# Reordering the front stage of a fused state-space, attention and quantised feed-forward kernel

### What is the reference?

```python
# state stage: per image 192 rows of 64 complex states
dt = exp(log_dt); A = -exp(inv_A_real) + 1j * A_imag; dtA = A * dt
C = B * x * (exp(dtA) - 1) / A
h = 2 * einsum('chn,hnl->chl', C, exp(dtA[:, :, None] * arange(512))).real
h = concatenate([h, txt], axis=1)                 # 192 + 128 rows of 512
# attention, 32 query heads on 8 key heads of 16
h = h + attention(layernorm(h), Wq, Wk, Wv, Wo, bo)
# feed-forward 512 -> 2048 -> 512, weights rounded to -1, 0, 1, rows to 8 bits
h = h + ffn(layernorm(h), w_gate, w_up, w_down)
# qlinear: scale = mean(|w|) + eps; wq = clip(round(w / scale), -1, 1)
```

### Which lines change?

- VectorE's front waits for single results instead of for all of its steps; the reciprocal of the squared rates moves ahead of the turns, and the text rows are normalised ahead of the step sines. The bf16 copy of the identity moves to GpSimd.
- ScalarE makes the cosine table first, and makes the time sines in two halves of the rows.
- Chunk 3 is not summed any more; `SUMMED` is chunks 4 to 6. The total of the gate weights' absolute sums is taken two chunks later.
- All four gate pieces are rounded on GpSimd (before, one on ScalarE). ScalarE sums the third up piece later, and applies one Exp to a spare column ahead of the copies of the rows.
- The loads behind the pause wait for all eight chunks; the output weights and the bias are issued behind the first score shifts. The bias is added after the up pieces are rounded.

```diff
-SUMMED = (3, 4, 5, 6)
+SUMMED = (4, 5, 6)
...
     def __call__(self, ins):
         self.n += 1
         ins.then_inc(self.sem, 1)
-
-    def settle(self):
-        self.eng.wait_ge(self.sem, self.n)
+        return self.n
+
+    def settle(self, n=None):
+        self.eng.wait_ge(self.sem, n or self.n)
...
-                        sp.wait_ge(s_k, CHUNKS - 1)
+                        sp.wait_ge(s_k, CHUNKS)
                     sp.dma_start(raw_slot[4 + r], I["w_up"][r]).then_inc(s_raw[4 + r], 16)
                 sp.dma_start(spreads, I["spreads"]).then_inc(s_sel, 16)
                 def load_down(r):
-                    if r == 0:
-                        sp.wait_ge(s_w1[0], 1)
-                    else:
-                        sp.wait_ge(s_gp, r)
+                    sp.wait_ge(s_gp, DOWN_ORDER.index(r) + 1)
                     sp.dma_start(raw_slot[r], I["w_down"][r]).then_inc(s_raw[r], 16)
...
                 for r in DOWN_ORDER:
                     load_down(r)
-                sp.dma_start(wo, I["wo"]).then_inc(s_wo, 16)
-                sp.dma_start(bias[:], I["bo"]).then_inc(s_bo, 16)
...
                 for g in range(1, KVH):
                     shifts(g)
+                    if g == 1:
+                        sp.dma_start(wo, I["wo"]).then_inc(s_wo, 16)
+                    if g == 2:
+                        sp.dma_start(bias[:], I["bo"]).then_inc(s_bo, 16)
                     if g == 3:
                         sp.wait_ge(s_rb, 3)
...
                     ins.then_inc(s_k, 1)
-                    if k == CHUNKS - 4:
+                    if k == CHUNKS - 2:
                         pe.wait_ge(s_xT, 1)
                         total(0, 1, bank[TOTALS])
...
+                act.wait_ge(s_wt, 1)
+                A(by_step(cos_half), absolute[:, NP:, :], ACT.Sin, scale=-PART, bias=cst[:, HALFPI:HALFPI + 1]).then_inc(s_ba, 1)
                 A(by_step(zr), absolute[:, 0:NP, :], ACT.Sin, scale=-PART, bias=cst[:, HALFPI:HALFPI + 1])
                 A(by_step(zin), fs[:, 0:NP, :], ACT.Sin, scale=-PART).then_inc(s_ba, 1)
-                act.wait_ge(s_wt, 1)
-                A(by_step(cos_half), absolute[:, NP:, :], ACT.Sin, scale=-PART, bias=cst[:, HALFPI:HALFPI + 1])
                 A(by_step(sinq)[:, 0:NQ // 2, :], fs[:, NP:, :], ACT.Sin, scale=PART)
                 A(by_step(sinq)[:, NQ // 2:, :], fs[:, NP:, :], ACT.Sin, scale=-PART).then_inc(s_ba, 1)
...
-                A(by_step(tw)[:, 0:NB // 2, :], ft, ACT.Sin, scale=-PART, bias=cst[:, SBI:SBI + 1])
-                A(by_step(tw)[:, NB // 2 + 1:, :], ft[:, 0:NB // 2 - 1, :], ACT.Sin, scale=cst[:, SSC:SSC + 1], bias=cst[:, SBI:SBI + 1]).then_inc(s_ts, 1)
+                for half in range(2):
+                    c = slice(NH // 2 * half, NH // 2 * half + NH // 2)
+                    A(by_step(tw)[:, 0:NB // 2, c], ft[:, :, c], ACT.Sin, scale=-PART, bias=cst[:, SBI:SBI + 1])
+                    A(by_step(tw)[:, NB // 2 + 1:, c], ft[:, 0:NB // 2 - 1, c], ACT.Sin, scale=cst[:, SSC:SSC + 1], bias=cst[:, SBI:SBI + 1]).then_inc(s_ts, 1)
...
                 act.wait_ge(s_xp, 1)
+                act.wait_ge(s_a2, 1)
...
                 abs_sum(1, 1, q_piece[0][0])
-                abs_sum(1, 2, q_piece[2][3])
                 act.wait_ge(s_k, 4)
                 copy_kernel(nc.scalar.copy, 0, 4).then_inc(s_kc, 1)
                 act.wait_ge(s_k, CHUNKS - 1)
                 copy_kernel(nc.scalar.copy, 4, 3).then_inc(s_kc, 1)
-                round_weights(0, 0)
...
+                A(sc[0][:, SPARE:SPARE + 1], mh[:], ACT.Exp)
                 rows_out(0, 2)
                 rows_out(2, 1)
+                abs_sum(1, 2, q_piece[2][3])
                 abs_sum(1, 3, q_piece[2][3])
...
+                pool.wait_ge(s_cst, 16)
+                g.tensor_copy(identb[:], ident).then_inc(s_ib, 1)
                 rstd(0, 1)
                 pool.wait_ge(s_g, 1)
                 pool.wait_ge(s_dec, 1)
-                pool.wait_ge(s_ba, 2)
+                pool.wait_ge(s_ba, 1)
                 pool.wait_ge(s_t0, 5)
                 halves = lambda x: x.rearrange("p h (u k) -> p h u k", u=2)
                 tt(halves(cosq), cos_half.unsqueeze(2).to_broadcast([128, NH, 2, NQ // 2]), halves(dec_q), ALU.mult).then_inc(s_bd, 1)
+                pool.wait_ge(s_ba, 3)
                 tt(sinq, sinq, dec_q, ALU.mult).then_inc(s_bd, 1)
-                pool.wait_ge(s_ts, 1)
                 pool.wait_ge(s_dt, 1)
                 for k in range(CHUNKS):
+                    pool.wait_ge(s_ts, 1 + 2 * k // CHUNKS)
                     c = slice(HJ * CH * k, HJ * CH * k + HJ * CH)
                     tt(T[:, c, :], tw[:, c, :], T[:, c, :], ALU.mult).then_inc(s_t, 1)
                 pool.wait_ge(s_ws, 1)
                 pool.wait_ge(s_abs, PIECES)
-                for r in range(1, PIECES):
+                pool.wait_ge(s_abs, PIECES + 2)
+                for r in DOWN_ORDER:
+                    if r == DOWN_ORDER[-1]:
+                        rstd(1, 3)
                     g.tensor_scalar(q_piece[0][r].bitcast(I16), raw_slot[r], inv[:, 0:1], 1.0, ALU.mult, ALU.mult).then_inc(s_gp, 1)
-                rstd(1, 3)
                 pool.wait_ge(s_xb, 2)
                 g.memset(vt, 1.0).then_inc(s_on, 1)
                 pool.wait_ge(s_ws, 2)
                 round_up(0)
-
-                pool.wait_ge(s_bo, 16)
-                tt(H0[:, 0, :], H0[:, 0, :], bias[:], ALU.add).then_inc(s_rb, 1)
-                tt(TX[:], TX[:], bias[:], ALU.add).then_inc(s_rb, 1)
-                tt(H0[0:64, 1, :], H0[0:64, 1, :], bias[0:64], ALU.add).then_inc(s_rb, 1)
-
                 pool.wait_ge(s_sp, len(SPREAD))
                 round_up(1)
                 round_up(2)
                 pool.wait_ge(s_qs[PAIRS - 1], 16 * TERMS)
                 round_up(3)
+
+                pool.wait_ge(s_bo, 16)
+                tt(H0[:, 0, :], H0[:, 0, :], bias[:], ALU.add).then_inc(s_rb, 1)
+                tt(TX[:], TX[:], bias[:], ALU.add).then_inc(s_rb, 1)
+                tt(H0[0:64, 1, :], H0[0:64, 1, :], bias[0:64], ALU.add).then_inc(s_rb, 1)
...
-                step(tt(S_(TA), S_(AIM), S_(DT), ALU.mult))
-                step.settle()
-                step(ts(S_(WC), S_(TA), 1.0 / (2 * math.pi), None, ALU.mult))
-                step.settle()
-                step(ts(S_(R1), S_(WC), ROUND, ROUND, ALU.add, ALU.subtract))
-                step.settle()
+                ta = step(tt(S_(TA), S_(AIM), S_(DT), ALU.mult))
+                step(tt(S_(NN), S_(EA), S_(EA), ALU.mult))
+                step.settle(ta)
+                wc = step(ts(S_(WC), S_(TA), 1.0 / (2 * math.pi), None, ALU.mult))
+                tb = step(tt(S_(TB), S_(AIM), S_(AIM), ALU.mult))
+                step.settle(wc)
+                r1 = step(ts(S_(R1), S_(WC), ROUND, ROUND, ALU.add, ALU.subtract))
+                step.settle(tb)
+                nn = step(tt(S_(NN), S_(NN), S_(TB), ALU.add))
+                step.settle(r1)
                 tt(S_(F1), S_(WC), S_(R1), ALU.subtract).then_inc(s_f1, 1)
+                step.settle(nn)
+                step(v.reciprocal(S_(NN), S_(NN)))
                 dve.wait_ge(s_f1, 1)
...
+                for k in range(1, NB // 2):
+                    last_turns = step_turns(k)
+                step(tt(S_(QA1), S_(EA), S_(NN), ALU.mult))
+                step(tt(S_(QA2), S_(AIM), S_(NN), ALU.mult))
+                step.settle(last_turns)
                 shifts_left(ft, n_t, T_BITS).then_inc(s_wt, 1)
+                dve.wait_ge(s_txt, 16)
+                text = step(v.bn_stats(st[:, 0, 0, :], TX[:]))
                 dve.wait_ge(s_p2, 16)
+                step(tt(S_(X1), S_(XR), S_(BS), ALU.mult))
+                step.settle(text)
+                v.bn_aggr(mv[:, 0, :], st[:, 0, 0, :]).then_inc(s_mv, 1)
                 dve.wait_ge(s_cst, 16)
                 s1, s2 = cst[:, S1:S1 + 1], cst[:, S2:S2 + 1]
-                step(tt(S_(X1), S_(XR), S_(BS), ALU.mult))
                 step(tt(S_(X2N), S_(XR), S_(BW), ALU.mult))
-                step(stn(S_(QA1), S_(XI), s1, S_(BW), ALU.mult, ALU.mult))
-                step(stn(S_(QA2), S_(XI), s2, S_(BS), ALU.mult, ALU.mult))
-                step(tt(S_(NN), S_(EA), S_(EA), ALU.mult))
-                step(tt(S_(TA), S_(AIM), S_(AIM), ALU.mult))
-                step.settle()
-                step(tt(S_(X1), S_(X1), S_(QA1), ALU.add))
-                step(tt(S_(X2N), S_(X2N), S_(QA2), ALU.add))
-                step(tt(S_(NN), S_(NN), S_(TA), ALU.add))
-                step.settle()
-                step(v.reciprocal(S_(NN), S_(NN)))
-                dve.wait_ge(s_txt, 16)
-                step(v.bn_stats(st[:, 0, 0, :], TX[:]))
-                step.settle()
-                v.bn_aggr(mv[:, 0, :], st[:, 0, 0, :]).then_inc(s_mv, 1)
-                step(tt(S_(QA1), S_(EA), S_(NN), ALU.mult))
-                step(tt(S_(QA2), S_(AIM), S_(NN), ALU.mult))
```

(92 more changed lines are left out.)

### What did one profiled run look like?

One profiled execution on the slowest core, in us unless ns is written; L12 is line 12 of the kernel. 1 busy time (PEld: TensorE's weight loads), 2 busy tenths in 40 slices (PEclk: granted clock), 3 DMA queues, 4 the chain that ended last, 5 costly groups with the idle time before them and its releaser, 6 DMA issues.

```text
span 186.3 us, 3662 instructions; the slowest of 8 cores (183.4 to 186.3 us)
## 1 busy us (share of the span) xinstructions
PE 137.8 (74%) x1414; PEld 80.6 (43%) x1418; DVE 133.1 (71%) x260; ACT 127.1 (68%) x257; POOL 61.7 (33%) x68
## 2 busy tenths in 40 slices
PE   0004002867899898599998998997998999899970
PEld 0003001856899676267333434333434344354540
DVE  1999999997362579754667768738997839887730
ACT  3999999995663557867876977963672255788400
POOL 2002099999935000729000000009921234201000
PEclk9999999999999999969999999999999999999998
DMA  5999999100499999650001000000000000000020
GB/s 123 297 298 336 343 336 343 63 4 4 153 251 303 334 343 332 129 127 17 6 1 29 2 6 1 1 1 5 0 0 0 0 4 0 0 0 4 0 113 28
DMA packets 6594, 20.19 MB, mean 108 GB/s; under 512 B 1010, under 2 KB 3570, under 8 KB 4658
## 3 DMA queue, kind: packets, MB, share of 16 engines
q1 hardware_dynamic: 6578, 19.97, 34.6%
HBM read 17.67 MB, written 0.66 MB: 98 GB/s over the span
## 4 chain that ended last, share of the span: by engine, by line
PE 42%; DVE 28%; DMA 9%; ACT 6%; issue 5%; POOL 4%; SPq 2%; DVEq 0%; POOLq 0%; ACTq 0%
DMA work<-work 7%; DVE quantised_weights L1282 7%; PE banks L581 4%; PE banks L525 4%; PE banks L615 4%; PE banks L559 4%; PE banks L456 4%; DVE work L296 4%; PE banks L732 4%; POOL work L1094 4%; PE banks L711 3%; PE banks L715 2%; DMA quantised_weights<-params 2%; SPq L372 2%; PE banks L563 2%
## 5 line engine op out<-in xcount | busy, mean ns | idle before, releaser
L1352 DVE TENSOR_REDUCE maxima<-banks 128x2 f32<-128x640 f32 x40 | 32.5, 819 | 14.5 <-PE banks L525 14.0
L1125 POOL TENSOR_SCALAR quantised_weights<-raw_weights,inverse_weight_scales 128x2048 int16<-128x2048 f32 x4 | 10.7, 2683 | 36.8 <-DVE inverse_weight_scales L1272 36.8
L957 ACT ACTIVATE raw_weights<-banks 128x320 f32<-128x320 f32 x40 | 16.0, 440 | 9.4 <-PE banks L559 5.6
L559 PE MATMUL banks<-work 98*128 98x320 bf16 x64 | 18.7, 310 | 1.7 <-DMA work<-attention_weights 1.1
L957 ACT ACTIVATE work<-banks 128x320 f32<-128x320 f32 x40 | 16.7, 441 | 4.7 <-PE banks L559 3.2
L525 PE MATMUL banks<-work 96*128 96x320 bf16 x80 | 18.1, 308 | 2.1 <-DMA work<-work 1.5
L827 ACT ACTIVATE quantised_weights<-raw_weights 128x2048 bf16<-128x2048 f32 x8 | 15.2, 1905 | 1.6 <-DMA raw_weights<-w_up 1.6
L439 PE MATMUL banks<-work 128*32 128x16 f32 x576 | 11.8, 214 | 4.6 <-POOL work L1094 2.1
L711 PE MATMUL banks<-quantised_weights,raw_weights 128*128 128x512 bf16 x62 | 14.3, 379 | 0.7 <-DVE work L1459 0.5
L456 PE MATMUL banks<-quantised_weights,attention_weights 128*128 128x128 f32 (+2 forms) x72 | 14.3, 353 | 0.0
L418 PE MATMUL banks<-constants 128*128 128x128 f32 x8 | 2.0, 438 | 16.2 <-DVE moments L1216 16.2
(11 more groups left out here) (237 smaller groups left out, 312.3 us busy)
## 6 DMA issues: line engine op xcount, KB each, us to landing
raw_weights<-w_gate SPq DMA_DIRECT2D x4, 1024.0 KB, 12.7
raw_weights<-w_up SPq DMA_DIRECT2D x4, 1024.0 KB, 23.0
raw_weights<-w_down SPq DMA_DIRECT2D x4, 1024.0 KB, 16.2
quantised_weights<-spreads SPq DMA_DIRECT2D x1, 1152.0 KB, 11.3
attention_weights<-wq SPq DMA_DIRECT2D x1, 1024.0 KB, 18.9
attention_weights<-wo SPq DMA_DIRECT2D x1, 1024.0 KB, 22.5
work<-work SPq DMA_DIRECT2D x12, 80.0 KB, 7.8
out<-raw_weights SPq DMA_DIRECT2D x2, 256.0 KB
```

The costliest lines, as they stand in the source:

```text
L559: ins = mm(o, ks[0:KR + 2, g, 128 * (u // 2):128 * (u // 2) + 128], qs[g // 2][0:KR + 2, GRP * (g % 2) + 2 * (u % 2) + h, :], start=True, ...
L957: A(dst, bank[h][:, 0:SEQ], ACT.Exp).then_inc(s_e, 1)
L1125: g.tensor_scalar(q_piece[2][r].bitcast(I16), raw_slot[r], inv[:, 2:3], 1.0, ALU.mult, ALU.mult).then_inc(s_w1[2], 1)
L1352: v.reduce_max(mx[:, 2 * r:2 * r + 2], ps[:, k:k + 2, 0:SEQ], axis=AX.X).then_inc(s_mr, 1)
```

### What were the times without the change?

| what | value |
|---|---|
| median of 3 runs | 191.69 us (189.17 to 191.81) |
| profiled execution, slowest core | 188.11 us, span 186.3 us |
| spans of the 8 cores | 183.4 to 186.3 us |
| PE busy | 137.8 us, 74% of the span |
| DVE busy | 133.1 us, 71% |
| ACT busy | 127.1 us, 68% |
| POOL busy | 61.7 us, 33% |
| chain that ended last | PE 42%, DVE 28%, DMA 9%, ACT 6%, issue 5%, POOL 4% |
| DMA | 20.19 MB, mean 108 GB/s |

### What did the forecast say?

The prediction took the front to be bound by waits on VectorE up to 38.5 us, then GpSimd's sums, with the later stages following. Sum: 191.7 - 3.3 (front) - 2.2 (transfers near 78 us) = 186.2 us, range 183.0 to 189.2.

### Did it help?

New time over old: 1.0217, so slower.

The changed kernel is slower: the ratio of its time to that of the kernel before is 1.0217, 95% interval 1.0153 to 1.0282. Its median is 203.17 us (192.69 to 204.80) against 190.43 us (188.77 to 191.81). What is left is 192.7 to 193.6 us for the changed kernel, and 188.8 and 189.2 for the one before.

What follows compares the result with a forecast made beforehand.

Steps and rivals of the forecast that it cites:

- The front is faster: VectorE's front, before TensorE's chunks: text, identity and cosine moves were to start the products near 28.6 us instead of 31.47.
- The step that failed: State kernel's chunks: GpSimd's three sums no longer trail the products; TensorE's burst starts about 3.3 us sooner, chunks end near 45.3.
- The transfers near 78 us: TensorE's waits before the attention loop: 2.2 us of 2.5 saved, with output weights and bias no longer ahead and held loads sooner.
- The two waits priced: TensorE's waits on transfers near 78 us: 1.05 us for the first shifts and 1.45 us for a query stack.
- The slower way that was named: Bias sums behind three GpSimd roundings hold up the queue issuing later score shifts: 7 us of waiting, ending near 193.2 us.
- The start of the sum: The whole kernel's time before the change, 191.7 us, from which the forecast took its two savings.

### Why was the prediction wrong?

The prediction was 186.2 us (183.0 to 189.2), faster; the kernel takes 192.9 us and is slower by 2.2%. The main cause is the one constant that takes chunk 3 out of GpSimd's sums. It gives TensorE 48 matmuls and 48 weight loads more: with it put back, and all the rest of the change kept, the kernel takes 187.1 us, 1.3% faster than before (ratio 0.987, 0.974 to 1.000). It costs that much only together with the rest of the change: alone in the kernel before it gives a ratio of 1.004 (0.999 to 1.009). In the changed kernel it uses up the time won in the front, and its further instructions put a load of TensorE's code on transfers that TensorE then waits for.

- **The front is faster: right.** It was said that moving the text and the identity and making the cosine first would start the products near 28.6 us. They start at 27.0 to 27.8 us, and TensorE's chunks at 29.5 us on average instead of 33.2.
- **The step that failed: three sums would let the chunks end 3.3 us sooner, near 45.3 us, as TensorE had time for both terms of chunk 3.** They end at 48.7 us; before it was 48.4. TensorE had no time: past 206 matmuls it went at the pace at which its instructions came, a block of 256 (128 matmuls, 128 weight loads) each 3.7 to 3.9 us on core 7, of which 2.5 us are matmuls. Before, most of these loads fell into waits for GpSimd. The first load, moreover, met the last weight loads: the gap behind the first 206 matmuls grew from 0.3 to 0.8 us to 2.7 to 3.4, and holding one more piece of weights brought it to 0.5 to 2.0 and the chunks' end to 46.6. With chunk 3 summed the chunks end at 47.3. The Trainium skill, page "Advanced Engine Details and Errata", section "ISA Cache", says that a line of that cache is 16 KB, or 256 instructions; the packets of 16,384 bytes and the stops 128 matmuls apart agree.
- **The transfers near 78 us would give 2.2 us: half right.** The waits for the first shifts (small transfers that a group's scores need) and for a query stack are gone, but 10 us later a wait of 0 to 1.3 us for the second group's shifts grew to 1.3 to 2.6, since six transfers of a query stack are issued ahead of them. The two waits priced were also those of one core: the 1.45 us for the stack stood on no other core, and the wait for the first shifts was nothing on two. On five of six cores an instruction load fell on the issue of that stack, and one issue ended only 0.4 us after the load: 1.1 to 1.9 us instead of 0.6. With 168 further instructions, which move the load away, the wait was 1.3 us on every core and the kernel 2.4 us faster (190.5 us) though it did more; with those shifts issued first the wait was gone (190.4 us).
- **What was not in the sum: the clock.** In the changed kernel, where TensorE waited 1.28 us for those shifts the granted clock stayed at 1.00; where it waited 1.68 to 2.58 us it fell, on core 7 to 0.66 over 88 to 92 us, the lower level of 1.2 GHz for part of that. From the second group's first score to the first output turn (the first transposes of outputs) it then took 12.3 to 13.4 us instead of 10.8. The length of the wait alone does not settle it: with one more piece of weights held, two cores waited 1.95 and 2.08 us and stayed at 1.00.
- **Nor: a collision of GpSimd and VectorE.** GpSimd's rounding of the last piece of gate weights (2.25 us) now starts right behind the reciprocal root and meets VectorE's second normalisation of rows, which took 2.12 us instead of 0.53. With the rounding put behind the normalisation the first score came 1.2 us sooner and the kernel took 191.2 us. The Trainium skill, page "SBUF — State Buffer", section "SBUF: two separate sides", describes the port pair that the two share as an exclusive lock, which a GpSimd instruction that starts first has for its whole length. The trace agrees: the rounding started first (55.35 against 55.75), and the normalisation ended 0.27 us after it (57.87 and 57.60).
- **The slower way that was named** was that the bias sums would hold up the queue and the time end near 193.2 us. The queue did hold up the shifts, but by the stack and the instruction load ahead of them; after the second group's, TensorE waited for no transfer of shifts, so the bias sums had no part in it. That 193.2 lies near the 192.9 measured is chance.
- **The start of the sum** was 191.7 us, the median before, 2.7 us above the 189.0 that the ratio compares with; 186.2 would still have been 1.5% below that.

The sum, changed kernel against the same with chunk 3 summed, at the first output turn (means): 1.3 us at the chunks' end, 0.4 up to the first score, 0.7 between it and the second group's first score (the held issue), 1.4 to 1.5 at the lower clock, together 3.8 us; on the slowest core 102.4 against 97.4 us. Against the kernel before, the same means give 0.2 us at the chunks' end, 1.2 up to the first score (the collision), 0.4 up to the second group's first score and 1.3 from there on, together 3.1 us. That the rest of the change is worth a gain of about 1.3%, not the 2.9% forecast, is the ratio with chunk 3 summed, 0.987 [0.974, 1.000]. Of its 5.8 us over the changed kernel a part is where the instruction loads fall, which the constant moves as well; no run separates the two there. Not tried: where exactly the load's request is held while weights are loaded, and why a load holds up an issue.

### What carries over to other kernels?

Many tiny matmuls cost instructions before they cost TensorE time: count them in blocks of 256 and look for "issue" gaps at equal distances before giving TensorE more of them to spare another engine. Code added or taken away moves all later instruction loads, so a change in one stage can lengthen a transfer's issue, and a wait, far behind it (here some 40 us behind); compare the times of the instruction packets in both traces. A short transfer that an engine waits for belongs ahead of long ones in its queue, above all where TensorE's clock fell behind the wait.

### What did the runs show of the hardware that was not expected?

- A query-stack transfer (80 KB) that SyncE issues while a 16,384-byte instruction load runs can be held until 0.38 to 0.40 us after the load's end: 1.11 to 1.90 us instead of 0.6 on cores 1 and 4 to 7 of the changed kernel, and in the kernel before on core 0 (76.30 to 77.82 us, load until 77.43). Not every issue is: the shifts (2.5 KB) issued over such a load on core 0 of the changed kernel took their usual 0.78 us (84.89 to 85.67, load 84.47 to 85.39).
- 84 matmul passes whose results nobody reads, added to shift the code, made the kernel 2.4 us faster (190.5 against 192.9 us).
- At 3.7 to 3.9 us per 256 instructions (core 7), small matmuls of 0.02 us filled about two thirds of the time, 2.5 us of each block. A granted clock of 1.00 in that stretch (core 7) or of 0.50 (core 5) made no difference that shows: the chunks ended at 48.55 and 48.36 us.
